# Two-layer attention decoder: the softmax shifts of the second cross-attention earlier and in pieces, its self-attention scores on four groups of 32 partitions

### What does this kernel compute?

```python
# x: (16, 56, 128), ctx: (16, 1500, 96), 16 heads; masks are all false
def layer(x, ctx):                        # layer 0: heads of 64; layer 1: heads of 8, causal, biases
    h = layernorm(x)
    q, k, v = heads(h @ wq), heads(h @ wk), heads(h @ wv)
    a = softmax(where(causal | key_mask, -inf, q @ k.T * scale))   # mask in layer 1 only
    x = x + (a @ v) @ wo + bo             # self-attention, 56 x 56 for each head
    h = layernorm(x)
    q, k, v = heads(h @ wq2), heads(ctx @ wk2), heads(ctx @ wv2)
    a = softmax(where(ctx_mask, -inf, q @ k.T * scale))            # mask in layer 1 only
    x = x + (a @ v) @ wo2 + bo2           # cross-attention, 56 x 1500 for each head
    h = layernorm(x)
    return x + mlp(h)                     # layer 0 gated, layer 1 plain gelu
y = layer1(layer0(x, ctx), ctx)
```

### What does the change do?

In the self-attention of layer 1 the 16 heads lie in four row groups of 32 partitions (four heads of 8 rows each), one PSUM bank for each group; a score product reads 32 rows and writes 4 heads. The penalties are rounded (`F32R`), one product for each bank over all 128 rows. The key block products 5 to 8 and the value products move to other banks and places. In the cross-attention the first shift is formed in two pieces, pairs 0 and 1 before the last maxima and pair 2 after them, in banks of their own; `FIRST_CLOCK` filler products stand between them. The maxima of part 1 go in threes over banks 0, 1 and 7, in the steps 0 to 2; those of part 2 in pairs in the steps 4 to 6. The shift of part 1 is formed within step 3, that of part 2 in step 7 ahead of the value products.

```diff
@@ -55,7 +55,7 @@
 MAX_AT = {12: (1, 1, 1, 1, 2, 1, 1, 2, 1, 1, 0, 0), 9: (1, 1, 1, 1, 1, 1, 1, 1, 1, 0, 0, 0)}
-LN_CLOCK, PAIR_CLOCK = 8, 2
+LN_CLOCK, PAIR_CLOCK, FIRST_CLOCK = 8, 2, 6
@@ -79,7 +79,8 @@
 FIRST_BANKS = (0, 6)
-KEY_BANKS = (3, 6, 4, 4, 5, 5, 4, 5, 2)
+KEY_BANKS = (3, 6, 4, 4, 5, 5, 5, 2, 6)
+SA1_BANKS = (6, 7, 2, 3)
@@ -102,7 +103,7 @@
-    return sum(maxima(layer, k) + 1 for k in range(u))
+    return sum(maxima(layer, k) + 1 for k in range(u)) - (layer == 1 and u > 0)
...
@@ -192,7 +193,8 @@
         mask_s, mask_k = sb("mask_s", [128, S], U8), sb("mask_k", [KPAD, B, NC], U8)
-        pen_s = sb("pen_s", [128, S])
+        pen_s, pen_r = sb("pen_s", [128, S]), sb("pen_r", [128, S], F32R)
+        ident_r = sb("ident_r", [128, 128], F32R)
...
@@ -391,11 +393,18 @@
             shift = m.unsqueeze(2).broadcast_to([128, 8, S])
-            if masked:
-                ins = dve.scalar_tensor_tensor(of_heads(probs, j), shift, FLOOR, src, ALU.min, ALU.add)
-            else:
-                ins = dve.tensor_tensor(of_heads(probs, j), src, shift, ALU.add)
-            ins.then_inc(sem(n + ".shift"), 1)
+            dve.tensor_tensor(of_heads(probs, j), src, shift, ALU.add).then_inc(sem(n + ".shift"), 1)
+        def shifted1_dve(dve, j):
+            dve.wait_ge(*upto("sa1.s", j + 1))
+            src = ps[:, SA1_BANKS[2 * j]:SA1_BANKS[2 * j] + 2, 0:4 * S].rearrange("p k (h s) -> p k h s", s=S)
+            m = hmax[:, 8 * j:8 * j + 8].rearrange("p (k h) -> p k h", k=2)
+            dve.tensor_reduce(m, src, AX.X, ALU.max, negate=True).then_inc(sem("sa1.hmax"), 1)
+            dve.wait_ge(*upto("sa1.hmax", j + 1))
+            dve.scalar_tensor_tensor(of_heads(probs, j).rearrange("p (k h) s -> p k h s", k=2),
+                                     m.unsqueeze(3).broadcast_to([128, 2, 4, S]), FLOOR, src, ALU.min, ALU.add
+                                     ).then_inc(sem("sa1.shift"), 1)
@@ -682,6 +691,8 @@
                         mm = value_pe(pe, bank, t, 0, t // 2, c, 6 + t % 2, probs_of(c, t), c == 0, c == NC - 1)
+            if n == STEPS - 2:
+                shift1_pe(pe, 1)
@@ -848,12 +859,12 @@
                 scores1_step_pe(pe, p)
-                maxima1_pair_pe(pe, slots_at(p)[0])
+                maxima1_slot_pe(pe, slots_at(p)[0])
+                if p == 2 * STEPS - 1:
+                    shift1_pe(pe, 2)
                 if p >= 1:
                     value_step_pe(pe, p - 1)
-                maxima1_pair_pe(pe, slots_at(p)[1])
-                if s == STEPS - 1 and u + 1 < PARTS:
-                    shift1_pe(pe, u + 1)
+                maxima1_slot_pe(pe, slots_at(p)[1])
@@ -911,13 +922,12 @@
         def cross1_dve(dve):
-            maxima1_pair_dve(dve, 0)
+            maxima1_slot_dve(dve, 0)
             for p in range(PARTS * STEPS):
                 u, s = p // STEPS, p % STEPS
                 for slot in slots_at(p):
-                    maxima1_pair_dve(dve, slot)
+                    maxima1_slot_dve(dve, slot)
                 if s == STEPS - 1 and u + 1 < PARTS:
-                    negated1_dve(dve, u + 1)
@@ -1036,38 +1046,38 @@
-        SLOTS = (maxima(1, 1) + maxima(1, 2)) // 2
-        SLOTS_AT = ((1, 2), (3, 4), (5, 6), (7, 8), (9, 10), (11, 12), (13, None), (14, None))
+        SLOTS_AT = ((1, 2), (None, 3), (4, 5), (None, None), (6, 7), (8, 9), (10, 11))
+        THREES = maxima(1, 1) // 3
+        MAXIMA_BANKS = ((), (0, 1, 7), (0, 1))
         def slots_at(p):
             return SLOTS_AT[p] if p < len(SLOTS_AT) else (None, None)
-        def pair1(slot):
-            u, first = (1, 0) if slot < maxima(1, 1) // 2 else (2, maxima(1, 1) // 2)
-            for i in (2 * (slot - first), 2 * (slot - first) + 1):
-                yield u, i
-        def maxima1_pair_pe(pe, slot):
+        def of_slot(slot):
+            u, n, first = (1, 3, 3 * slot) if slot < THREES else (2, 2, 2 * (slot - THREES))
+            for i in range(first, first + n):
+                yield u, i, MAXIMA_BANKS[u][i % n]
+        def maxima1_slot_pe(pe, slot):
             if slot is None:
                 return
-            for u, i in pair1(slot):
-                g = pieces(1, u) + i
+            for u, i, bank in of_slot(slot):
+                g, banks = pieces(1, u) + i, len(MAXIMA_BANKS[u])
                 if i == 0:
                     pe.wait_ge(*upto("ca1.qr", u + 2))
                     pe.wait_ge(*upto("keys.r", NB * (u + 1)))
-                pe.wait_ge(*upto("ca1.free", g - 1))
-                maximum1_pe(pe, u, i, g % 2)
-        def maxima1_pair_dve(dve, slot):
+                pe.wait_ge(*upto("ca1.free", max(pieces(1, u), g - banks + 1)))
+                maximum1_pe(pe, u, i, bank)
+        def maxima1_slot_dve(dve, slot):
             if slot is None:
                 return
-            for u, i in pair1(slot):
+            for u, i, bank in of_slot(slot):
                 j, pair, k, t = piece1(u, i)
-                g = pieces(1, u) + i
-                dve.wait_ge(*upto("ca1.piece", g + 1))
-                dve.tensor_reduce(pmax[0:QT, u % B, t, k:k + 1], ps[0:QT, g % 2, 0:BLK], AX.X, ALU.max
+                dve.wait_ge(*upto("ca1.piece", pieces(1, u) + i + 1))
+                dve.tensor_reduce(pmax[0:QT, u % B, t, k:k + 1], ps[0:QT, bank, 0:BLK], AX.X, ALU.max
@@ -1078,44 +1088,69 @@
         def first_maxima1_dve(dve):
             for k in range(maxima(1, 0) // 2):
                 bank = FIRST_BANKS[k % 2]
                 j, pair, block_, t = piece1(0, 2 * k)
                 dve.wait_ge(*upto("ca1.piece", 2 * k + 2))
                 dve.tensor_reduce(pmax[0:QT, 0, t:t + 4:3, block_], ps[0:QT, bank:bank + 2, 0:BLK], AX.X, ALU.max
                                   ).then_inc(sem("ca1.free"), 2)
-        def negated1_dve(dve, u):
+                if k == 2 * NB:
+                    dve.wait_ge(*upto("floors", 1))
+                    dve.wait_ge(*upto("n4_zero", 1))
+                    dve.wait_ge(*upto("ca1.free", 4 * NB))
+                    negated1_dve(dve, 0, slice(0, 2))
+                if k == 2 * NB + 1:
+                    first_shift1_dve(dve, 0, slice(0, 2))
+            dve.wait_ge(*upto("ca1.free", maxima(1, 0)))
+            negated1_dve(dve, 0, slice(2, 3))
+            first_shift1_dve(dve, 1, slice(2, 3))
+        def negated1_dve(dve, u, pairs):
             n = TILE_HEADS[u]
-            dve.wait_ge(*upto("ca1.free", pieces(1, u) + maxima(1, u)))
-            if u > 0:
-                dve.wait_ge(*upto("ca1.piece", pieces(1, u)))
-            else:
-                dve.wait_ge(*upto("floors", 1))
-                dve.wait_ge(*upto("n4_zero", 1))
-            to = n4[0:QT, 0:n, :].rearrange("p i (j t z) -> p t j i z", j=2, t=2)
+            to = n4[0:QT, pairs, :].rearrange("p i (j t z) -> p t j i z", j=2, t=2)
             for t in range(2):
                 dve.tensor_reduce(to[:, t, :, :, 0],
-                                  pmax[0:QT, u % B, 0:2 * n, 0:NB + 1].rearrange("p (j i) k -> p j i k", j=2),
+                                  pmax[0:QT, u % B, 0:2 * n, 0:NB + 1].rearrange("p (j i) k -> p j i k", j=2)[:, :, pairs, :],
                                   AX.X, ALU.max, negate=True).then_inc(sem("ca1.neg"), 1)
+        def shift_products_pe(pe, bank, pairs):
+            for pair in range(pairs.start, pairs.stop):
+                mm = pe.matmul(ps[:, bank, pair * QT:(pair + 1) * QT], n4[0:QT, pair, :], ident[0:QT, 0:QT],
+                               start=True, stop=True)
+            return mm
+        def first_shift1_pe(pe, i, pairs):
+            pe.wait_ge(*upto("ca1.neg", 2 * i + 2))
+            shift_products_pe(pe, 2 + i, pairs).then_inc(sem("first_shift.rows"), 1)
+        def first_shift1_dve(dve, i, pairs):
+            of = slice(pairs.start * QT, pairs.stop * QT)
+            dve.wait_ge(*upto("first_shift.rows", i + 1))
+            dve.wait_ge(*upto("ca1.qb", 1))
+            dve.tensor_tensor(part(q_full, 0)[:, of], ps[:, 2 + i, of], part(q_base, 0)[:, of], ALU.add
+                              ).then_inc(sem("first_shift.q"), 1)
         def shift1_pe(pe, u):
             g = pieces(1, u) + maxima(1, u)
-            pe.wait_ge(*upto("ca1.neg", 2 * u + 2))
-            pe.wait_ge(*upto("ca1.free", g - 1))
-            for pair in range(TILE_HEADS[u]):
-                mm = pe.matmul(ps[:, g % 2, pair * QT:(pair + 1) * QT], n4[0:QT, pair, :], ident[0:QT, 0:QT],
-                               start=True, stop=True)
-            mm.then_inc(sem("ca1.piece"), 1)
+            pe.wait_ge(*upto("ca1.neg", 2 * u + 4))
+            shift_products_pe(pe, 0, slice(0, TILE_HEADS[u])).then_inc(sem("ca1.piece"), 1)
         def shift1_dve(dve, u):
             g = pieces(1, u) + maxima(1, u)
+            dve.wait_ge(*upto("ca1.free", g))
+            dve.wait_ge(*upto("first_shift.rows", 2))
+            if u == 2:
+                dve.wait_ge(*upto("ca1.piece", pieces(1, u)))
```

(86 more changed lines are left out.)

### What did one profiled run look like?

How to read it: one execution, slowest core, us unless ns; L and a number is a source line. 1 busy time by engine, 2 the same in 40 slices (tenths; PEclk the granted TensorE clock), 3 DMA queues, 4 the chain that set the end, 5 groups by cost and what they waited for, 6 DMA issues and landing times.

```text
span 214.2 us, 4055 instructions; the slowest of 8 cores (212.3 to 214.2 us)
## 1 busy us (share of the span) xinstructions
PE 192.0 (90%) x1670; PEld 154.0 (72%) x1670; DVE 115.4 (54%) x215; ACT 113.7 (53%) x190; POOL 59.8 (28%) x77
## 2 busy tenths in 40 slices
PE   0498979899999999999999999999789959977895
PEld 0485967678788789888877976886447647756794
DVE  4039777798676566741233458259854762750031
ACT  2046367397787775687965643523133424455432
POOL 7600067974224423223550431233000000000010
PEclk9999999999999999999999999999955995999999
DMA  4999950000000000000000000000000000000000
GB/s 100 309 301 318 269 188 0 6 0 2 0 3 0 0 0 3 0 0 0 0 5 0 0 0 3 0 3 2 0 0 3 0 3 0 3 3 3 0 3 12
DMA packets 3458, 8.25 MB, mean 39 GB/s; under 512 B 784, under 2 KB 1296, under 8 KB 3440
## 3 DMA queue, kind: packets, MB, share of 16 engines
q1 hardware_dynamic: 3152, 7.92, 12.5%
q10 hardware_dynamic: 288, 0.08, 0.2%
HBM read 7.93 MB, written 0.07 MB: 37 GB/s over the span
## 4 chain that ended last, share of the span: by engine, by line
PE 75%; DVE 13%; ACT 4%; issue 4%; DMA 3%; POOL 1%; ACTq 0%; DVEq 0%; POOLq 0%
PE ps L1138 7%; PE ps L1036 5%; PE ps L606 4%; PE ps L599 4%; PE ps L653 4%; PE ps L655 4%; PE ps L600 4%; PE ps L654 4%; PE ps L660 4%; DVE pmax L1085 4%; PE ps L518 3%; DMA cols<-in_cols 3%; DVE pmax L538 3%; ACT pT L623 3%; PE ps L348 3%
## 5 line engine op out<-in xcount | busy, mean ns | idle before, releaser
L633 POOL TENSOR_TENSOR p_lo<-pT,p_hi 125x448 fp32r<-125x448 f32 x20 | 23.8, 1191 | 40.9 <-ACT p_hi L629 40.9
L623 ACT ACTIVATE pT<-ps 125x2016 f32<-125x2016 f32 (+1 forms) x12 | 20.0, 1664 | 27.5 <-PE ps L1138 27.5
L614 ACT ACTIVATE pT<-ps 125x448 f32<-125x448 f32 x48 | 26.1, 544 | 13.6 <-PE ps L606 12.6
L629 ACT CAST p_hi<-pT 125x448 fp32r<-125x448 f32 x48 | 27.2, 568 | 1.4
L1070 DVE TENSOR_REDUCE pmax<-ps 112x1 f32<-112x500 f32 x30 | 19.1, 674 | 14.7 <-PE ps L1036 14.7
L319 POOL TENSOR_TENSOR rstd<-var,neg_half 128x1 f32<-128x1 f32 x6 | 3.3, 556 | 83.0 <-DVE var L301 83.0
L545 DVE TENSOR_REDUCE pmax<-ps 128x1 f32<-128x500 f32 x30 | 19.9, 676 | 11.7 <-PE ps L518 11.6
L633 DVE TENSOR_TENSOR p_lo<-pT,p_hi 125x448 fp32r<-125x448 f32 x28 | 18.4, 659 | 12.3 <-ACT p_hi L629 11.9
L1138 PE MATMUL ps<-q_bd,k_t 32*125 32x168 f32 (+1 forms) x288 | 16.1, 362 | 2.6 <-ACT pT L623 1.5
L599 PE MATMUL ps<-q_lo,c_hi 96*125 96x448 f32 x48 | 18.2, 380 | 0.0
L653 PE MATMUL ps<-p_hi,cv_hi 125*97 125x448 f32 x48 | 17.7, 370 | 0.1
(11 more groups left out here) (185 smaller groups left out, 365.4 us busy)
## 6 DMA issues: line engine op xcount, KB each, us to landing
ctxa<-in_ctx SPq DMA_DIRECT2D x2, 594.0 KB, 11.3
full<-in_full SPq DMA_DIRECT2D x1, 541.0 KB, 13.4
sa_wq<-in_sa_wq SPq DMA_DIRECT2D x1, 512.0 KB, 6.4
sa_wk<-in_sa_wk SPq DMA_DIRECT2D x1, 512.0 KB, 7.8
sa_wv<-in_sa_wv SPq DMA_DIRECT2D x1, 512.0 KB, 8.7
sa_wo<-in_sa_wo SPq DMA_DIRECT2D x1, 512.0 KB, 10.1
ca_wq<-in_ca_wq SPq DMA_DIRECT2D x1, 512.0 KB, 15.0
ca_wo<-in_ca_wo SPq DMA_DIRECT2D x1, 512.0 KB, 17.7
```

The source lines that it names most:

```text
L614: act.activation(pT[g % DEPTH], ps[0:KP, 2 + g % 3, 0:HS], ACT.Exp, scale=scale).then_inc(sem(n + ".p"), 1)
L623: act.activation(pT_step[p % 2][:, 0:ROW_TILES * cols_].rearrange("p (k r x) -> p r k x", k=STEP_CHUNKS, r=ROW_TILES), ps[0:KP, SCORE_BANK ...
L629: act.copy(p_hi[g % DEPTH][:, :], pT[g % DEPTH][:, :]).then_inc(sem("ca0.ph"), 1)
L633: eng.tensor_tensor(p_lo[g % DEPTH][:, :], pT[g % DEPTH][:, :], p_hi[g % DEPTH][:, :].bitcast(F32), ALU.subtract).then_inc(sem("ca0" + sig ...
```

### What were the times without the change?

| | |
|---|---|
| median of 3 runs | 216.38 us (216.15 to 216.43) |
| the profiled execution | 215.98 us, span of the slowest core 214.2 us |
| spans of the cores | 212.3 to 214.2 us |
| busy: TensorE, VectorE, ScalarE, GpSimd | 192.0, 115.4, 113.7, 59.8 us |
| layer 1 self-attention, up to its projection | 126.6 to 138.8 us |
| first maxima of the cross-attention | 143.5 to 155.9 us |
| its three parts | 156.7 to 206 us |

### Faster or slower?

The kernel now needs 3.8% less time.

The changed kernel takes 208.3 us (median of three runs, 207.63 to 208.79), the kernel before 216.4 us: ratio 0.9624, 95% interval 0.9589 to 0.966, so 8.1 us off. A fourth run of the changed kernel, in which the cores of one die showed a lower clock, took 225.5 us and is left out. The forecast was 207.0 us with a range of 203.6 to 210.6. The profiled execution took 208.34 us, its slowest core spans 206.5 us (204.3 to 206.5 over the cores).

What follows compares the result with a forecast made beforehand. TensorE's work was taken to set the self-attention, and the shifts, their waits and the lower clock to lie on the cross-attention's path. 2.0 + 0.5 + 3.0 + 4.5 - 0.7 = 9.3 us off gave 207.0 us, range 203.6 to 210.6.

Steps and rivals of the forecast that it cites:

- Self-attention: Layer 1 self-attention, where TensorE's work sets the stage: cheaper penalty and score products take 2.0 us off.
- First shift: Cross-attention: first shift mostly done before the last maxima, its bank no longer holding up the next product: 0.5 us off.
- Waits at the later shifts: Cross-attention: two later shifts, issued a step after their maxima behind other products, hide TensorE's idle 2.0 and 1.0 us: 3.0 us.
- Clock: Cross-attention, two stretches after idle spots: six fillers and missing gaps hold the clock, some four slow steps: 4.5 us back.
- The charge of 0.7 us for VectorE's pace: Cross-attention: part 1's 18 maxima in three steps (12.1 us of VectorE), plus the split shift's extra VectorE instructions: 0.7 us lost.
- the hidden shift: Cross-attention: each later shift, issued a step after its maxima behind other products, hides TensorE's idle time: 3.0 us for both.
- The slower case: Parts 0 and 1: TensorE, waiting for VectorE between threes, stays at the lower clock throughout: about 217.5 us; slower: chance 0.03.
- The forecast without the clock's part: Whole kernel, if the 4.5 us expected from holding the clock in the cross-attention are left out: about 211 us.

### Why was the prediction right, and where its terms were off?

The forecast of 9.3 us off (207.0 us) stood against 8.1 us measured (208.3 us), inside its range of 203.6 to 210.6 us. That it came so close is in part luck: each of its five terms was off, by 0.3 to 1.1 us, in both directions. Stages below are means over the cores of the profiled executions.

**The main cause.** The gain comes mostly from finishing the maxima of the second and third part of the cross-attention one step before their shifts are needed. With just the last maxima of each part put back into the last step (and the shifts behind that step) the kernel took 214.5 us; with the maxima early and the shifts still behind the step it took 208.6 us: 5.8 us. It works in two ways. TensorE no longer stands still for the last maxima and the negation, and because it does not, its granted clock does not fall from 2.4 to 1.2 GHz behind the second part's shift. From the last exponential of the first part to the first of the third the cores took 22.2 us before and 16.4 us after. With filler products alone in the kernel before, every wait left in place and the clock at 1.00, the same stretch took 21.1 us, of which 0.7 us are the fillers' own: so 1.9 of the 5.8 us are the clock, 3.9 us the waits. The self-attention, changed alone, took 1.5 us off (215.1 us), and holding the clock at the start of the first part gives most of the rest.

**Self-attention: 2.0 us foreseen, 1.5 measured.** Right in kind, 0.5 us too large. The forecast put the penalty products at 0.4 us instead of 1.65, the score products at 0.45 us a pair instead of 0.90, and let everything else stay. The score products came out cheaper than that (0.56 us for all). The penalties did not: they stretch from 127.34 to 128.66 us, 1.3 us, because the fourth waits 0.38 us for ScalarE's copy of the values, whose bank it takes, and then takes 0.37 us itself. The timeline of the changed kernel:

```profile
127.34 0.57 PE L1338 MATMUL ps<-pen_r,ident_r 128*128 128x224 f32 x3
...
128.29 0.37 PE L1338 MATMUL ps<-pen_r,ident_r 128*128 128x224 f32 x1 [0.38 <-ACT vals L1257]
...
130.15 0.58 ACT L1232 COPY k_t<-ps 128x500 f32<-128x500 f32 x1 [1.91 <-PE ps L1226]
...
130.78 0.50 PE L1224 MATMUL ps<-c_lo,k_wr 96*128 96x500 f32 x1
```

The second wait is short: the key product starts just as the copy that clears its bank ends, 0.74 us after the value projection began, where the same two stood 0.53 us apart before.

The Trainium skill, TensorE: Matmul & The Clock Gate (Part 3: Packing small matmuls — row/col tiling), says that matmuls on distinct row groups of 32 run side by side. The trace agrees: the eight score products took 0.56 us, where two pairs of twice the columns took 0.85 and 0.90 us.

**First shift: 0.5 us foreseen, nothing of its own measured.** The forecast expected a gain from doing most of this shift ahead of the last maxima. The tail behind the last maxima did get shorter, but the negation and the sum that VectorE now does ahead of them make those maxima end 0.9 us later in the stage (15.8 us after its start instead of 14.9, core 4), which takes all of it back. From the layer norm to the first scores the changed kernel took 17.1 us; the kernel before with fillers alone, its shift in one piece, took 17.1 us too. So the 0.2 us by which the stage is shorter than in the kernel before (17.3 us) are the clock. That the six fillers there would hold the clock was right, and is what counted: without them the kernel took 211.3 us, 3 us more.

**Waits at the later shifts: 3.0 us foreseen, 3.9 measured.** This term was too small: the filled waits show that 3.9 us came from the removed waits and from the maxima that moved ahead. The forecast counted TensorE's idle time only, not what left the last step.

**Clock: 4.5 us foreseen over both stretches, about 3.4 delivered.** This is the step that failed. The price was right: filler products alone, in the kernel before, took 4.2 us off (212.4 against 216.7 us, the clock at 1.00 through the three parts). The clock was to hold through both stretches. It held behind the second part's shift, but in the first part it fell again, on core 4 at 160.5 us instead of 155.5 us, and on every other core of that execution too. The stretch from the first scores to the last exponential of the first part took 13.5 us against 14.4 before and 11.7 with the clock held by fillers: a third of what was there to gain.

Maxima in threes come faster than VectorE takes them, at 0.67 us each, so TensorE waits in four short gaps, and the clock falls behind them. With fillers in those gaps the clock stayed at 1.00, and the two steps behind them took 7.0 us instead of 9.3 on core 4 and 8.2 on core 0. That leaves an estimated 1.2 us at the lower clock on seven cores and 2.3 us on core 4. The charge of 0.7 us for VectorE's pace left this effect out: the wait was counted, not the clock behind it. The wait itself cost some 0.4 us (10.9 us from the first exponential to the fourth, by that estimate, against 10.5 with fillers in the kernel before). The 3.4 us are an estimate as well: 0.2 us ahead of the first scores, 2.7 less the remaining 1.4 in the first part, 1.9 behind it.

The Trainium skill describes a related case, TensorE: Matmul & The Clock Gate (A second HAM failure mode: psum-queue depth-cycling): in a kernel that cycles through PSUM banks, frequent short idles between groups of matmuls make the clock swing. The trace agrees for the fall in the first part, behind four waits on a cycle of three banks, though it shows one fall and not a swing.

So the errors largely cancelled: the waits were put 0.9 us too small and the charge 0.3 us too large, while the clock was put 1.1, the self-attention 0.5 and the first shift 0.5 us too large. The terms as measured add up to 8.4 us, of 8.1 measured.

**Placing the shifts sooner within the step: little.** The forecast gave the hidden shift the credit for the closed gaps. With both shifts put back behind the step the kernel took 208.6 us against 208.3, inside both intervals, and the stage 16.8 us against 16.4. The earlier maxima did it.

**The slower case did not come.** TensorE did wait for VectorE between the threes, as that case had it, but the clock came back after 3.4 us (6.8 on core 4) and not only after two parts. Its price of 217.5 us is not worked out from the eight steps that it names. The forecast without the clock's part would be 211.6 us by its own terms, not about 211.

### What carries over to other kernels?

Ask what a chain of small steps waits for (here maxima, negation, rows, sum) and finish its producer one step early; where its consumer then stands in the step mattered little here. Price an idle spot of TensorE twice: the spot itself, and the slow products behind it; filler products in the unchanged kernel measure the second price alone, but each has to fit into the gap. When products are moved ahead of a slower consumer, look for short waits at their new place, as the clock can fall behind them. Compare stages over all cores: here the slowest core alone would have told another story of the first part.

### What did the runs show of the hardware?

- Short waits in a row can be followed by a fall of the granted clock from 1.00 to 0.50. Four times in a row a maximum product came 0.59 us after the one before it, where such products stand 0.21 to 0.23 us apart when nothing holds them: nearly 0.4 us of waiting each. TensorE counts as 1.77 us busy of each 2.00 us there, so the busy shares hardly show them. The clock fell on all eight cores of this execution (158.9 to 161.7 us), but with the same waits in another kernel on six of eight only. In the changed kernel, core 4 (PE, PEld, DVE, ACT, POOL, then the granted clock):

```profile
156.00:158.00 2.00, 1.77 (x24) 0.97 (x16) 2.00 (x5) 1.34 (x1) 0.00 (x0) 1.00 0.00 0
158.00:160.00 2.00, 1.77 (x19) 0.93 (x22) 2.00 (x4) 0.51 (x1) 0.00 (x0) 1.00 0.00 0
160.00:162.00 2.00, 2.00 (x50) 1.81 (x44) 0.70 (x2) 1.39 (x1) 0.00 (x0) 0.62 0.04 8
162.00:164.00 2.00, 2.00 (x17) 1.01 (x13) 0.72 (x2) 0.46 (x1) 0.00 (x0) 0.50 0.00 0
```

- Mixing fillers and maxima costs more than either alone. Fillers (full precision, 128 columns) took 0.22 us each back to back, but two of them between rounded maxima (500 columns) took 0.64 us; a lone maximum between fillers took 0.40 us, one within a row of maxima 0.21 to 0.23. That is about 0.2 us at each change, and it is why the fillers between the maxima cost more than they were planned for. Whether the precision, the shape or the place in the array makes the change dear is not shown.
